# Who copies the stored tiles of y out of PSUM: ScalarE or VectorE

## The chip, the cores and the metric

The kernel runs on one core of one Trainium2 chip. The metric is the device time of one execution in microseconds; the median of the runs counts.

## The reference

x has 32 images of 512 channels and 56 x 56 = 3136 positions, in fp32. The block computes

```python
g   = group_norm(x, 32 groups)                 # per image, no affine
k   = conv[:, 0, 0][i + o]                     # 512 x 512, constant along anti-diagonals
y   = einsum('bchw,oc->bohw', g, k)            # a 1x1 convolution
out = x + relu(gamma * (y - mean(y)) / sqrt(var(y) + eps) + beta)   # mean, var per channel over all images
```

The mean and the variance run over all images, so nothing of the output can be made before all of x has been seen once.

## The kernel before

**Two passes.** The first pass (up to about 1540 us) reads x and gathers the statistics of y; the second reads x again, forms y anew and writes the output. The matrix products run in fp16: each operand is split in a high and a low half, and a product is three fp16 products added up in PSUM. The first pass takes the images one by one, in pairs (h = 0, 1): `window(j, h)` on each engine is one image, and the hardware loop runs two windows per turn, 14 turns, with a pair ahead of it and one behind it.

**Two ways to the variance.** An image has 7 chunks of 448 positions, in 5 units: 0 (two chunks), 1, 2, 3 (two chunks), 4. For units 0 and 3 (TURNED) g is transposed by the DMA and TensorE adds up its Gram matrix in three banks (L1049). For units 1, 2 and 4 (DIRECT, d = 0, 1, 2) y itself is formed in four banks, one bank for each tile of 128 channels (L1035 to L1037), and VectorE takes its statistics by `bn_stats` (count_y, L475). Three of these units of a pair, (h, d) = (0, 1), (0, 2) and (1, 2), are kept (KEPT): their y is copied into one of two slots of y_sb in SBUF and stored to DRAM, for the second pass.

**Rows and banks.** A unit of y has two rows, each of two tiles (places 0, 1 and 2, 3); row r of a window is d = r // 2. `both` forms the part that the two tiles of a row share, in the first one's bank; ScalarE's `seed` copies it to the other bank (L839); `low_and_high` adds to each and signals y_done. The next unit's `both` for the same place may start only when the bank has been read: `freed` waits for y_moved where the unit is kept, and for y_counted where not. So in an even image rows 2 to 5 are copied, in an odd one rows 4 and 5.

**The order on TensorE.** For each row r: both(r + 1), Gram blocks, low_and_high(r), Gram blocks. Both of row 4 waits for the banks of row 2, of row 5 for those of row 3; the next image's rows 0 and 1 wait for rows 4 and 5.

**The order on ScalarE.** Written out by hand in its `window`: normalise (L812), the high-half casts (make_hi, L827), the casts of x's sums (sum_hi, L832), the seeds, and the copies of y (keep_y, L854), each at a fixed place. Row 5's copies stand in the next window, behind sum_hi(2) and ahead of normalise(3).

**The order on VectorE.** In its `window`: low halves (make_lo, L463) of units 2, 3, 4, and of the next image's 0 and 1; between them the counting of x for the image after next (count_x, L418), the coefficients, and count_y for rows 0 to 5. count_y of a kept row waits for y_moved and counts the copy in SBUF.

**The others.** GpSimd makes the other part of the low halves (L748), the sums of x (L758) and their low halves (L764). SP issues all DMAs in one queue: for units 0 and 3 a transpose of the high half (L325), a load, a transpose of the low half (L335); for each unit a load of x (L295) once both parts of its low half are made; the stores of y (L301) behind units 0 and 2.

The lines that matter most:

```python
def freed(j, h, d, place):
    j0, h0, d0 = (j, h, d - 1) if d else (j + h - 1, 1 - h, DIRECTS - 1)
    if d0 in KEPT[h0]:
        return y_moved, kept(j0, h0, d0, place)
    return y_counted, TILES * (2 * j0 + h0) + CT * d0 + place + 1
```

Of the kernel before, what the change touches and what calls it, by code (L numbers as in the profile page):

```python
# [19 lines left out]
KEPT = ((1, 2), (2,))  # L20
# [12 lines left out]
def conv_block_kernel(nc, x, conv, gamma, beta, group_avg, out):  # L33
    B, C, S = x.shape
    CT = C // P
    NCH = 7
    N = S // NCH
# [6 lines left out]
    NSP = len(SPILLED)  # L44
    FORMED = [l for l in range(U) if l not in SPILLED]
    NF = len(FORMED)
    CH = CT // 2
    YS = 2
# [6 lines left out]
    ROWS = CH * DIRECTS  # L55
    TILES = CT * DIRECTS
# [3 lines left out]
    KEEPS = [(h, d) for h in range(2) for d in KEPT[h]]  # L60
# [17 lines left out]
    with ExitStack() as ctx:  # L78
        def sb(name, shape, dt=F32):
            return ctx.enter_context(nc.sbuf_tensor(name, shape, dt))  # L80

        def sem(name):
            return ctx.enter_context(nc.semaphore(name))
# [3 lines left out]
        y_sb = sb("y_sb", [P, YS, CT, N])  # L87
# [48 lines left out]
        y_stats = sb("y_stats", [P, 2, CT, DIRECTS, 6])  # L136
# [15 lines left out]
        banks = [ctx.enter_context(nc.psum_tensor(f"y_ps{i}", [P, 512], F32)) for i in range(CT)]  # L152
# [57 lines left out]
        y_done = sem("y_done")  # L210
        y_moved = sem("y_moved")
        y_counted = sem("y_counted")
        y_out = [sem(f"y_out_{i}") for i in range(YS)]
# [27 lines left out]
        ORDER = [0, 2, 1, 3]  # L241
# [14 lines left out]
        def keep_slot(h, d):  # L256
            return KEEPS.index((h, d)) % YS

        def kept(j, h, d, place):

            return CT * (NSP * j + KEEPS.index((h, d))) + place + 1
# [18 lines left out]
        def begins(j, h=0):  # L280
            return type(j) is int and j == 0 and h == 0

        def after(j, h):
            return j + (h + 1) // 2, 1 - h
# [116 lines left out]
        def _(dve):  # L401
            v = nc.vector
# [62 lines left out]

            def count_y(j, h, row):
                m, d = 2 * j + h, row // CH
                stored = d in KEPT[h]
                for place in range(2 * (row % CH), 2 * (row % CH) + 2):
                    ot, ps = ORDER[place], banks[place][:, 0:N]  # L470
                    if stored:
                        dve.wait_ge(y_moved, kept(j, h, d, place))
                    else:
                        dve.wait_ge(y_done, TILES * m + CT * d + place + 1)
                    v.bn_stats(y_stats[:, h, ot, d, :], y_sb[:, keep_slot(h, d), ot, :] if stored else ps).then_inc(y_counted, 1)  # L475

            def y_moments(m, h):
                dve.wait_ge(y_counted, TILES * (m + 1))
# [63 lines left out]
            def window(j, h, ahead=True, counted=True):  # L542
# [9 lines left out]
                if ahead:  # L552
                    deviations(m + 1)
                count_y(j, h, 0)

                make_lo(j, h, 3)
                if counted:
                    count_x(j + 1, h, 1)
                count_y(j, h, 1)

                if ahead:
                    coefficients(m + 1, h1)
                make_lo(j, h, 4)
                if counted:
                    count_x(j + 1, h, 4)
                count_y(j, h, 2)

                if ahead:
# [228 lines left out]
        def _(act):  # L797
            a = nc.scalar

            def std(image):  # L800
                act.wait_ge(var_ready, image + 1)
                a.activation(g_std[:, :], var_ps, ACT.Sqrt, bias=gn_eps[:, 0:1]).then_inc(std_ready, 1)

            def save_coefficients(j, h):
                act.wait_ge(coef_ready, 2 * j + h + 1)
                a.copy(coef_all[:, 2 * j + h], coef[:, h, 0:2]).then_inc(coef_saved, 1)

            def normalise(j, h, u):
                bias = 1 if u in DIRECT else 2
                for ct in range(CT):  # L810
                    xt = xbuf[:, h, ct, unit_cols(u)]
                    last = a.activation(xt, xt, ACT.Identity, bias=coef[:, h, bias, ct:ct + 1],  # L812
                                        scale=coef[:, h, 0, ct:ct + 1])
                last.then_inc(g_ready, 1)

            def make_hi(j, h, u):
                m, n = 2 * j + h, UNITS * (2 * j + h) + u
                if u in DIRECT:
                    if not begins(j, h):
                        act.wait_ge(y_done, TILES * (m - 1) + CT * (DIRECT.index(u) + 1))  # L820
                elif not (begins(j, h) and u == 0):
                    i = TURNED.index(u)
                    act.wait_ge(hi_turned[1 - i], 16 * (m + i))
                    act.wait_ge(lo_ready, n - (u - TURNED[0] if i else UNITS - TURNED[1]) + 1)
                    act.wait_ge(lo1_ready, n - (u - TURNED[0] if i else UNITS - TURNED[1]) + 1)
                act.wait_ge(g_ready, n + 1)
                a.copy(unit_split(u)[:, 0, 0:CT], xbuf[:, h, :, unit_cols(u)]).then_inc(hi_ready, 1)  # L827

            def sum_hi(j, h, u):
                m, d = 2 * j + h, DIRECT.index(u)  # L830
                act.wait_ge(x_sum_ready, DIRECTS * m + d + 1)
                a.copy(d_split[d][:, 0, CT:], x_sum[:, :, :]).then_inc(sum_hi_ready, 1)  # L832

            def seed(j, h, row):
                m, d, place = 2 * j + h, row // CH, 2 * (row % CH)
                act.wait_ge(both_done, ROWS * m + row + 1)
                if not (begins(j, h) and d == 0):
                    act.wait_ge(*freed(j, h, d, place + 1))
                a.copy(banks[place + 1][:, 0:N], banks[place][:, 0:N]).then_inc(seeded, 1)  # L839

            def keep_y(j, h, row):

                d, m = row // CH, 2 * j + h
                slot, first = keep_slot(h, d), type(j) is int and j == 0
                for place in range(2 * (row % CH), 2 * (row % CH) + 2):
                    act.wait_ge(y_done, TILES * m + CT * d + place + 1)
                    if place == 0:
                        k = KEEPS.index((h, d))
                        uses = [i for i in range(NSP) if i % YS == slot]
                        if uses[0] < k or not first:  # L850
                            act.wait_ge(y_out[slot], 16 * (len(uses) * j + uses.index(k)))
                            h0, d0 = KEEPS[k - YS if uses[0] < k else uses[-1]]
                            act.wait_ge(y_counted, TILES * (2 * j - (0 if uses[0] < k else 2) + h0) + CT * (d0 + 1))
                    a.copy(y_sb[:, slot, ORDER[place], :], banks[place][:, 0:N]).then_inc(y_moved, 1)  # L854

            def window(j, h, ahead=True):
                j1, h1 = after(j, h)

                sum_hi(j, h, 2)
                if not begins(j, h):  # L860
                    keep_y(j + h - 1, 1 - h, ROWS - 1)
                normalise(j, h, 3)
                seed(j, h, 1)
                make_hi(j, h, 3)

                normalise(j, h, 4)
                seed(j, h, 2)
                make_hi(j, h, 4)
                if ahead:
                    std(2 * j + h + 1)  # L870

                sum_hi(j, h, 4)
                if ahead:
                    save_coefficients(j1, h1)
                    normalise(j1, h1, 0)
                seed(j, h, 3)
                if ahead:
                    make_hi(j1, h1, 0)
                if 1 in KEPT[h]:
                    keep_y(j, h, 2)  # L880

                if ahead:
                    normalise(j1, h1, 1)
                else:
                    prepare2()
                seed(j, h, 4)
                if ahead:
                    make_hi(j1, h1, 1)

                if ahead:  # L890
                    sum_hi(j1, h1, 1)
                if 1 in KEPT[h]:
                    keep_y(j, h, 3)
                seed(j, h, 5)

                if ahead:
                    normalise(j1, h1, 2)
                keep_y(j, h, ROWS - 2)
                if ahead:
                    seed(j1, h1, 0)  # L900
                    make_hi(j1, h1, 2)
                else:
                    keep_y(j, h, ROWS - 1)

            def prepare2():
                act.wait_ge(coef_saved, B)
                for i in range(GRAMS):
                    act.wait_ge(hi_turned[i], 16 * B)
                    act.wait_ge(lo_turned[i], 16 * B)
                normalise_high2(0, 0, True)  # L910
# [83 lines left out]
            seed(0, 0, 0)  # L994
            make_hi(0, 0, 2)
            window(0, 0)
            window(0, 1)
            with act.Fori(1, PAIRS - 1) as j:
                window(j, 0)
# [195 lines left out]
```

## Time and profile before

| | us |
|---|---|
| median of 3 runs (lowest, highest) | 2830.12 (2829.53, 2831.98) |
| the profiled execution, its own time | 2828.45 |
| its span | 2826.6 |
| busy TensorE, ScalarE, VectorE, GpSimd | 2619.4, 2368.1, 2337.7, 1678.9 |
| mean granted clock of TensorE | 0.993 |

The span is that of the profiler's records; the execution took 1.85 us more. All durations below are from this execution. Busy time of TensorE is modelled, and its matmuls overlap: each shows its length in the pipeline, and the next starts before its end. A number in square brackets behind a timeline row is the time for which the engine was idle ahead of it, and who released it.

### The profile page before, as it was taken

How to read it: one execution, taken by the hardware profiler on the slowest of the kernel's cores; microseconds unless marked ns; L12 is line 12 of the kernel's file. 1: busy time of each engine (PE TensorE's matmuls, PEld its weight loads, DVE VectorE, ACT ScalarE, POOL GpSimd, SP SyncE). 2: the span in 40 equal slices, each digit the busy share in tenths (PEclk: the TensorE clock that was granted, in tenths of full speed). 3: DMA queues.
4: the chain of work that ended last, by engine and by line, in shares of the span. 5: the costliest groups of instructions: out<-in, count | busy, mean ns of one | idle time of the engine just before them, and what ended most of it. 6: DMA issues, size and time to landing. Idle time of an engine off the chain costs nothing.

```text
span 2826.6 us, 42574 instructions
## 1 busy us (share of the span) xinstructions
PE 2619.4 (93%) x14468; PEld 1414.4 (50%) x14468; DVE 2337.7 (83%) x4039; ACT 2368.1 (84%) x2978; POOL 1678.9 (59%) x772
## 2 busy tenths in 40 slices
PE   2999999999999999999999999999999999999998
PEld 0555555555555555555555444444444444444444
DVE  7776767777777767777755999999999999999998
ACT  4777777787877777777874999999999999999997
POOL 3666666666667666666563655565556555555554
PEclk9999999999999999999999999999999999999999
DMA  8999998999989898999994599999999999999997
GB/s 282 254 242 260 243 264 242 256 247 242 261 248 255 240 265 239 263 243 250 253 243 141 221 352 355 374 351 365 362 352 354 348 348 359 381 357 368 358 351 281
DMA packets 701095, 824.68 MB, mean 292 GB/s; under 512 B 472240, under 2 KB 560432, under 8 KB 700976
## 3 DMA queue, kind: packets, MB, share of 16 engines
q1 hardware_dynamic: 700976, 823.19, 90.7%
q8 instruction: 63, 1.03, 0.1%
q14 instruction: 56, 0.46, 0.0%
HBM read 456.13 MB, written 249.56 MB: 250 GB/s over the span
## 4 chain that ended last, share of the span: by engine, by line
ACT 26%; issue 26%; POOL 19%; DMA 12%; PE 11%; DVE 5%; SPq 1%; POOLq 0%; ACTq 0%; DVEq 0%
DMA arena<-arena 8%; ACT arena L944 8%; POOL arena L748 8%; POOL arena L758 5%; ACT arena L925 5%; POOL arena L788 4%; DMA y_sb<-y_scratch 3%; ACT y_ps L951 3%; ACT g_ps L951 3%; ACT arena L939 3%; ACT xbuf L812 2%; POOL arena L764 2%; DVE arena L665 2%; PE y_ps L1035 1%; PE y_ps L1037 1%
## 5 line engine op out<-in xcount | busy, mean ns | idle before, releaser
L748 POOL TENSOR_TENSOR arena<-xbuf,arena 128x896 f16<-128x896 f32 x224 | 548.8, 2462 | 384.0 <-ACT arena L827 371.1
L1049 PE MATMUL g_ps<-arena 128*128 128x256 f16 (+2 forms) x4480 | 768.2, 322 | 7.2 <-DMA arena<-arena 7.2
L788 POOL TENSOR_TENSOR arena<-arena 128x896 f16<-128x896 f32 x176 | 415.1, 2358 | 538.5 <-DVE arena L665 538.5
L1049 PEld LDWEIGHTS g_ps<-arena 128*128 128x128 f16 x4480 | 439.6, 98 | 338.2 <-issue 22.3
L812 ACT ACTIVATE xbuf<-xbuf,coef 128x448 f32<-128x448 f32 (+1 forms) x640 | 530.1, 901 | 0.0
L1035 PE MATMUL y_ps<-arena,d_hi 128*128 128x448 f16 x1472 | 520.3, 353 | 0.0
L1037 PE MATMUL y_ps<-arena,d_lo 128*128 128x448 f16 x1472 | 520.3, 353 | 0.0
L1036 PE MATMUL y_ps<-arena,d_hi 128*128 128x448 f16 x1472 | 520.3, 353 | 0.0
L418 DVE BATCH_NORM_STATS2 x_stats<-xbuf 128x6 f32<-128x448 f32 x896 | 488.2, 609 | 9.2 <-DMA xbuf<-x 9.2
L463 DVE TENSOR_TENSOR arena<-xbuf,arena 128x896 f16<-128x896 f32 (+1 forms) x160 | 297.9, 1862 | 113.4 <-ACT arena L827 104.5
L827 ACT CAST arena<-xbuf 128x1792 f16<-128x1792 f32 (+1 forms) x160 | 364.5, 2278 | 0.1
L785 POOL TENSOR_TENSOR arena<-arena 128x896 f16<-128x896 f32 x176 | 332.9, 1891 | 31.5 <-ACT arena L939 31.4
L475 DVE BATCH_NORM_STATS2 y_stats<-y_sb 128x6 f32<-128x448 f32 x192 | 114.9, 619 | 270.9 <-ACT y_sb L854 269.4
L944 ACT CAST arena<-arena 128x1792 f16<-128x1792 f32 x176 | 296.2, 1683 | 0.0
L925 ACT ACTIVATE arena<-xbuf,coef 128x448 f32<-128x448 f32 x352 | 249.7, 763 | 44.6 <-POOL arena L788 43.5
L764 POOL TENSOR_TENSOR arena<-arena 128x896 f16<-128x896 f32 x96 | 181.2, 1888 | 170.7 <-ACT arena L832 170.7
L832 ACT CAST arena<-arena 128x896 f16<-128x896 f32 x96 | 90.1, 939 | 188.4 <-POOL arena L758 188.4
L951 ACT ACTIVATE y_ps<-y_ps,bn_b,bn_a 128x448 f32<-128x448 f32 x352 | 244.3, 694 | 2.4 <-PE y_ps L1037 2.3
L758 POOL TENSOR_TENSOR arena<-xbuf 128x896 f32<-128x896 f32 x96 | 215.0, 2240 | 7.4 <-ACT xbuf L812 7.4
L1035 PE MATMUL g_ps<-arena,d_hi 128*128 128x448 f16 x528 | 186.4, 353 | 35.4 <-DVE y_ps L673 35.4
L681 DVE TENSOR_TENSOR xbuf<-y_ps,xbuf 128x448 f32<-128x448 f32 x352 | 217.1, 617 | 1.0 <-ACT y_ps L951 1.0
L1037 PEld LDWEIGHTS y_ps<-arena,d_lo 128*128 128x128 f16 x1472 | 144.3, 98 | 135.6 <-issue 1.7
(123 smaller groups left out, 4764.9 us busy)
## 6 DMA issues: line engine op xcount, KB each, us to landing
xbuf<-x SPq DMA_DIRECT2D x154, 1792.0 KB, 12.0
out<-xbuf SPq DMA_DIRECT2D x96, 1792.0 KB, 13.4
xbuf<-x SPq DMA_DIRECT2D x140, 896.0 KB, 5.9
y_scratch<-y_sb SPq DMA_DIRECT2D x48, 896.0 KB, 7.9
y_sb<-y_scratch SPq DMA_DIRECT2D x32, 896.0 KB, 17.1
out<-xbuf SPq DMA_DIRECT2D x32, 896.0 KB, 9.6
arena<-y_scratch SPq DMA_DIRECT2D x16, 896.0 KB, 18.9
arena<-arena SPq DMA_TRANSPOSE x128, 8.8
```

The source lines that it names most:

```text
L418: last = v.bn_stats(x_stats[:, h, ct, k, :], xbuf[:, h, ct, cols(k)])
L748: last = p.tensor_tensor(at[:, 1, ct:ct + step], xbuf[:, h, ct:ct + step, unit_cols(u)], at[:, 0, ct:ct + step], ALU.subtract)
L788: p.tensor_tensor(split[:, (NF * j + r) % SPLITS, 1, CH:CT], g2[:, (NF * j + r) % 2, CH:], split[:, (NF * j + r) % SPLITS, 0, CH:CT], ALU. ...
L812: last = a.activation(xt, xt, ACT.Identity, bias=coef[:, h, bias, ct:ct + 1], scale=coef[:, h, 0, ct:ct + 1])
L827: a.copy(unit_split(u)[:, 0, 0:CT], xbuf[:, h, :, unit_cols(u)]).then_inc(hi_ready, 1)
L925: last = a.activation(g2[:, (NF * j + r) % 2, ct, :], xbuf[:, h, ct, cols(k)], ACT.Identity, bias=coef[:, h, 1, ct:ct + 1], scale=coef[:, ...
L944: a.copy(split[:, (NF * j + r) % SPLITS, 0, 0:CT], g2[:, (NF * j + r) % 2]).then_inc(hi2_ready, 1)
L951: a.activation(ps, ps, ACT.Relu, bias=bn_b[:, ot:ot + 1], scale=bn_a[:, ot:ot + 1]).then_inc(relu_ready, 1)
L1035: t.matmul(ps, w[0][:, tile], hi, start=(c == 0 and not add), stop=False, skip_group_check=add)
L1036: t.matmul(ps, w[0][:, tile], lo, start=False, stop=False, skip_group_check=add)
L1037: last = t.matmul(ps, w[1][:, tile], hi, start=False, stop=(c == CH - 1), skip_group_check=add)
L1049: return t.matmul(out, left, right, start=start, stop=False, skip_group_check=True)
```

## The change

VectorE makes the copies of the kept tiles, right ahead of their counting, and ScalarE makes none. A row's two copies come first, then its two counts. The waits for a free slot of y_sb (the store of its last content, and the count of it) move along to VectorE. On ScalarE the copies go from their four places in the window and from the end of the last one; the rest of its order stands.

```diff
             def count_y(j, h, row):
                 m, d = 2 * j + h, row // CH
-                stored = d in KEPT[h]
-                for place in range(2 * (row % CH), 2 * (row % CH) + 2):
-                    ot, ps = ORDER[place], banks[place][:, 0:N]
-                    if stored:
+                places = range(2 * (row % CH), 2 * (row % CH) + 2)
+                if d in KEPT[h]:
+                    keep_y(j, h, d, places)
+                for place in places:
+                    ot, source = ORDER[place], banks[place][:, 0:N]
+                    if d in KEPT[h]:
                         dve.wait_ge(y_moved, kept(j, h, d, place))
+                        source = y_sb[:, keep_slot(h, d), ot, :]
                     else:
                         dve.wait_ge(y_done, TILES * m + CT * d + place + 1)
-                    v.bn_stats(y_stats[:, h, ot, d, :], y_sb[:, keep_slot(h, d), ot, :] if stored else ps).then_inc(y_counted, 1)
+                    v.bn_stats(y_stats[:, h, ot, d, :], source).then_inc(y_counted, 1)
+
+            def keep_y(j, h, d, places):
+                m, k, slot = 2 * j + h, KEEPS.index((h, d)), keep_slot(h, d)
+                uses = [i for i in range(NSP) if i % YS == slot]
+                if places[0] == 0 and (uses[0] < k or not (type(j) is int and j == 0)):
+                    dve.wait_ge(y_out[slot], 16 * (len(uses) * j + uses.index(k)))
+                    h0, d0 = KEEPS[k - YS if uses[0] < k else uses[-1]]
+                    dve.wait_ge(y_counted, TILES * (2 * j - (0 if uses[0] < k else 2) + h0) + CT * (d0 + 1))
+                for place in places:
+                    dve.wait_ge(y_done, TILES * m + CT * d + place + 1)
+                    v.tensor_copy(y_sb[:, slot, ORDER[place], :], banks[place][:, 0:N]).then_inc(y_moved, 1)
...
             (ScalarE)
-            def keep_y(j, h, row):
...
             def window(j, h, ahead=True):
                 j1, h1 = after(j, h)
                 sum_hi(j, h, 2)
-                if not begins(j, h):
-                    keep_y(j + h - 1, 1 - h, ROWS - 1)
                 normalise(j, h, 3)
...
                     make_hi(j1, h1, 0)
-                if 1 in KEPT[h]:
-                    keep_y(j, h, 2)
...
                     sum_hi(j1, h1, 1)
-                if 1 in KEPT[h]:
-                    keep_y(j, h, 3)
                 seed(j, h, 5)
                 if ahead:
                     normalise(j1, h1, 2)
-                keep_y(j, h, ROWS - 2)
-                if ahead:
                     seed(j1, h1, 0)
                     make_hi(j1, h1, 2)
-                else:
-                    keep_y(j, h, ROWS - 1)
```

## Rows read from the trace of the kernel before

**Rows 1.** Windows, one turn: PE, PEld, DVE, ACT, POOL busy (x); clock, DMA share, GB/s.

```profile
851.90:943.30 91.40, 86.12 (x507) 48.96 (x506) 67.02 (x137) 71.30 (x84) 58.63 (x27) 1.00 0.93 251
```

**Rows 2.** The waits of the first pass: us in total, times, longest.

```profile
DVE y_stats L475 <- ACT y_sb L854: 269.4, 117, 8.2
...
PE y_ps L1035 <- ACT y_sb L854: 63.4, 45, 2.1
...
PE g_ps L1049 <- DMA arena<-arena: 7.2, 15, 1.0
```

**Rows 3.** TensorE's timeline: start, us, engine, line, what, [idle before it].

```profile
882.94 1.74 PE L1049 MATMUL g_ps<-arena 128*128 128x512 f16 x10
884.52 0.35 PE L1035 MATMUL y_ps<-arena,w_hi 128*128 128x448 f16 x1
884.71 0.35 PE L1036 MATMUL y_ps<-arena,w_hi 128*128 128x448 f16 x1
...
902.87 3.31 PE L1049 MATMUL g_ps<-arena 128*128 128x512 f16 x20
908.21 0.36 PE L1035 MATMUL y_ps<-arena,w_hi 128*128 128x448 f16 x1 [2.04 <-ACT y_sb L854]
...
916.81 0.36 PE L1035 MATMUL y_ps<-arena,w_hi 128*128 128x448 f16 x1 [1.88 <-ACT y_sb L854]
...
923.37 0.35 PE L1035 MATMUL y_ps<-arena,w_hi 128*128 128x448 f16 x1
```

**Rows 4.** ScalarE's timeline over the same stretch.

```profile
879.84 0.94 ACT L832 CAST arena<-arena 128x896 f16<-128x896 f32 x1
...
883.57 4.21 ACT L812 ACTIVATE xbuf<-xbuf,coef 128x896 f32<-128x896 f32 x4
...
888.14 3.17 ACT L827 CAST arena<-xbuf 128x3584 f16<-128x3584 f32 x1
...
907.63 0.95 ACT L854 COPY y_sb<-y_ps 128x448 f32<-128x448 f32 x2
...
916.23 0.96 ACT L854 COPY y_sb<-y_ps 128x448 f32<-128x448 f32 x2
```

**Rows 5.** VectorE's timeline over the same stretch.

```profile
881.83 0.94 DVE L428 BATCH_NORM_AGGREGATE x_mv<-x_stats 128x2 f32<-128x42 f32 x4
...
891.35 2.02 DVE L463 TENSOR_TENSOR arena<-xbuf,arena 128x1792 f16<-128x1792 f32 x1 [1.40 <-ACT arena L827]
...
899.88 2.19 DVE L418 BATCH_NORM_STATS2 x_stats<-xbuf 128x6 f32<-128x448 f32 x4
...
911.49 2.19 DVE L418 BATCH_NORM_STATS2 x_stats<-xbuf 128x6 f32<-128x448 f32 x4
```

**Rows 6.** VectorE's copies from PSUM to SBUF, between the passes: busy us, mean ns.

```profile
L495 DVE COPY y_sb<-g_ps 128x384 f32<-128x384 f32 x1 | 0.5, 548 | 0.0
...
L495 DVE COPY y_sb<-g_ps 128x256 f32<-128x256 f32 x1 | 0.4, 415 | 0.0
```

**Rows 7.** GpSimd's timeline over the same stretch.

```profile
891.40 5.57 POOL L748 TENSOR_TENSOR arena<-xbuf,arena 128x896 f16<-128x896 f32 x2 [6.80 <-ACT arena L827]
...
916.40 1.88 POOL L764 TENSOR_TENSOR arena<-arena 128x896 f16<-128x896 f32 x1 [1.05 <-ACT arena L832]
```

**Rows 8.** SP's queue over the same stretch, and the landing time of L335's transposes.

```profile
885.99 0.50 SPq L301 DMA_DIRECT2D y_scratch<-y_sb  x1
...
897.48 7.94 SPq L335 DMA_TRANSPOSE arena<-arena  x1
```

```profile
DMA to landing us min/median/max: 9.9/10.2/10.5
```

**Rows 9.** Windows of three short stretches (columns as in rows 1).

```profile
883.00:884.00 1.00, 1.00 (x7) 0.52 (x6) 0.55 (x2) 0.86 (x2) 1.00 (x1) 1.00 0.00 0
885.50:891.30 5.80, 5.80 (x35) 3.32 (x34) 4.26 (x16) 5.80 (x6) 0.00 (x0) 1.00 0.73 216
893.00:897.00 4.00, 4.00 (x25) 2.19 (x23) 3.93 (x10) 3.14 (x5) 4.00 (x3) 1.00 1.29 194
```

More of the change, by code:

```diff
@@ L839, in seed @@
                 a.copy(banks[place + 1][:, 0:N], banks[place][:, 0:N]).then_inc(seeded, 1)
-            def keep_y(j, h, row):
[L843 to L854, printed above, removed]
             def window(j, h, ahead=True):
```

## The prediction

> **What bounds the kernel now.** The change touches the first pass alone, so I read that pass first. The windows of one turn of its steady loop (two images) say that 91.4 us hold 86.12 us of busy TensorE, 71.30 of ScalarE and 67.02 of VectorE, at a granted clock of 1.00 and a DMA share of 0.93 [rows 1]. TensorE is the bound; the question is what its 5.3 us of idle time per turn are.
>
> The list of waits for the whole first pass answers: TensorE idles 63.4 us, in 45 places, for ScalarE's copy of y out of PSUM (L854), and 7.2 us, in 15 places, for the transposing DMA. VectorE waits 269.4 us for the same copies [rows 2]. That is three places for each of 15 pairs of images. TensorE's timeline shows the two long ones, where row 4 waits for row 2's banks and row 5 for row 3's: 2.04 us ahead of the product at 908.21 and 1.88 at 916.81 [rows 3]; the third is behind row 4 of the odd image. Each costs somewhat more than it shows: without a wait the next product starts 0.16 us before the modelled end of the one ahead (882.94 + 1.74 against 884.52) [rows 3]. So the stalls cost 63.4 + 45 x 0.17 = 71 us.
>
> Why is the copy late? ScalarE's timeline: row 2's tiles are copied at 907.63, although the Gram products behind them started at 902.87, because normalise and the 3.2 us cast stand ahead in its queue. Row 3's are copied at 916.23 [rows 3, 4]. VectorE is free by then: its count of x ended at 899.88 + 2.19 = 902.07, the next at 911.49 + 2.19 = 913.68, and it only waited [rows 5].
>
> **The change, part by part.** *Removed from ScalarE:* 12 copies per turn (192 in all), and the waits for the products ahead of them. Row 5's copies hold up normalise(3), which started at 883.57, though ScalarE had finished the cast before them at 879.84 + 0.94 = 880.78 [rows 4].
>
> *Added to VectorE:* the same 12 copies. No PSUM-to-SBUF copy of 448 columns is in the trace; 384 columns take 0.55 us and 256 take 0.41 [rows 6], so 448 take 0.548 + 64 x 0.133/128 = 0.62 us. VectorE's instructions overlap a little: four counts of x over as many columns take 2.19 us, 0.55 each [rows 5], and I take the same 0.55 for a copy in line. That is 12 x 0.55 = 6.6 us per turn, and VectorE's busy time goes from 67 to 73.6 us of some 86: it fits. The instructions are not on TensorE's path as long as they start when the tile is ready. Bounds: 0 on the path, and 0.62 for each of the tile pairs TensorE waits on.
>
> *Row 2* (even images): VectorE is free at 902.07. The products end at 902.87 + 0.16 = 903.0, those of the first tile six products of 0.19 earlier, at 901.9, so the tiles are out at 902.7 and 903.7. TensorE wants the bank at 902.87 + 3.31 - 0.17 = 906.01 [rows 3, 5]. The 2.04 us stall goes. *Row 3:* all is 2.2 us earlier on TensorE, which wants the bank at 912.7. VectorE first has to subtract the low half (waiting for ScalarE's cast) and count x. ScalarE's chain moves up by 2 us (below), so the cast is done near 905.7, the subtraction near 907.9, the count at 910.1, the first copy at 910.8: 1.9 us to spare. This stall goes too. *Row 4:* it is like row 2 in both images; the third stall goes. *The moved wait:* VectorE now waits at rows 2 and 4 for the slot's last store too, with its low halves and counts queued behind. That store is issued at 885.99 [rows 8], 16 us ahead of the copy at 902; nothing. *Row 5:* TensorE wants the bank at 884.52. VectorE's aggregation ends at 881.83 + 0.94 = 882.77 [rows 5], the first copy at 883.4, the second at 883.9: 1.1 us to spare for the first.
>
> *What VectorE does later:* it now copies two tiles and then counts them. For row 5 the count ends at about 884.9 instead of 884.3, so its part of the next low half, the load behind it on SP's queue, and the store's successor move by 0.6 us. At this place the DMA engines idle (share 0.00 at 883 to 884) [rows 9], so the delay costs nothing by itself, but it pushes the load and the store of y (885.99) [rows 8] towards the transposes.
>
> *What ScalarE does earlier:* normalise(3), 4.2 us, can run from 880.8 to 885.0 and no longer stands between the product and the seed. The seed then waits for the product (884.52 + 6 x 0.19 = 885.65), 0.5 us; the cast takes 3.17 and ends at 889.3 instead of 888.14 + 3.17 = 891.3: 2.0 us earlier against TensorE [rows 3, 4].
>
> *The ring of the other engines.* From this cast on the rest follows in a fixed order: GpSimd's two low halves 5.57 us (891.40), its sum, ScalarE's cast, normalise(0), seed and cast, GpSimd again, down to the low half of the sum that ends at 916.40 + 1.88 = 918.28 [rows 7]. That is 27.0 us from 891.3. In the new schedule it ends at 889.3 + 27.0 = 916.3. TensorE, with 2.2 + 2.05 us less stall, wants it at 923.37 - 4.2 = 919.2 [rows 3]. 2.9 us are spare. So neither ScalarE nor GpSimd takes over.
>
> *The transposes.* The low-half transpose is issued at 897.48, 6.2 us after the cast, and lands 10.2 us after (9.9 to 10.5) [rows 8]: 16.4 us in all, so at 889.3 + 16.4 = 905.7 in the new schedule. TensorE wants it behind the product of row 4, six times 0.19 long: at 906.01 + 1.13 = 907.1, for a start of the window at 885.65. 1.4 us are spare, if nothing else is in flight. But the load and the store issued around 886 to 886.6 need about 5.8 us (share 0.73 from 885.50 to 891.30) [rows 9], and the first transpose now starts 2 us earlier, into them. If all of that overlap (up to 3 us) is passed on, TensorE waits 1.5 us in every image; if none is, the 7.2 us of DMA waits go as well. I take 0.6 us in 31 images, 18.6 us, against 7.2 + 15 x 0.17 = 9.8 now: a loss of 8.8 us. The value is my choice between the ends, nearest to the rows that exist, which show half a microsecond where the transpose was late.
>
> *The end of the pass:* the last tiles are copied, then counted, on one engine: two copies and two counts in line instead of a pipeline of two engines, about 0.6 us more before the variance, once.
>
> **Sum.** -71.1 + 8.8 + 0.6 = -61.7 us. The profiled execution took 2828.45 us, 1.7 under the median of 2830.12. 2828.45 - 61.7 = 2766.8; on the median 2768.4.
>
> **A rule against the trace.** VectorE and GpSimd hinder each other here: two GpSimd subtractions that start with VectorE's two-source one take 5.57 us where one alone takes 1.88, so 1.8 us more than 3.76, about VectorE's 2.02 [rows 5, 7]. If the new copies did the same, each would hold GpSimd's ring by 0.55 us. Up to 4 copies behind the cast of an even image could fall on GpSimd's busy stretches, 2.2 us, still under the 2.9 spare; the sum stays, and I give it no more than a share of rival 2's chance. The Trainium skill (SBUF — State Buffer, § Who interferes with whom) says that a VectorE instruction with at most one SBUF input, outside the two-port modes, does not contend with GpSimd; by that rule copies whose source is in PSUM leave GpSimd's ring alone, and this share of the chance would be nothing.
>
> **Rivals.**
> 1. *The DMA becomes the bound.* The share is 0.93 already, and a turn of 87 us would need nearly all of that. For it: the transposes' 1.4 us slack and the overlap above. Against: the share is above 1 (1.29) while a transpose runs [rows 9], so it is no ceiling, and each image has a stretch with none, as from 883 to 884. Worked out: 1.5 + 0.17 us of wait in 31 images, 52 us, less 9.8: 42 of the 71 lost, 2830.1 - 71.1 + 42 + 0.6 = 2801.6. Chance 0.18.
> 2. *VectorE comes late, slower than before.* It serves its queue in order, so a copy stands behind low halves that wait for ScalarE's cast or the transpose. Place: rows 5 and 3. Decides once VectorE is more than 1.1 us late at row 5 in each image; the stall then repeats 32 times. To undo the gain it must cost more than 71/32 = 2.2 us per image, so a lateness of 3.3 us. A lateness of 4 gives 2.9 x 32 = 93 - 71 = 22 us more, 2852. For it: the extra 6.6 us per turn and the order. Against: the 269.4 us it waits now [rows 2]. With GpSimd blocked by the copies, the same end. Chance 0.06.
> 3. *No change.* The stalls go, but a ring of other engines holds the period. Adding 27.0, the product 1.1, seed 0.5, two casts 2.6, normalise 4.2, seed and cast 3.6 gives 39.0 us for an image, against TensorE's 43: the ring has 4 us to spare. Chance 0.03. 2830.
> 4. *The change doesn't do what it says*, in that the copies are placed where the tile is still late (VectorE behind the count of x), and half of the stalls stay: 2830 - 35 = 2795. Chance 0.05, taken with the first.
>
> **How the numbers follow.** The forecast case has 0.68, rival 1 0.18, rival 4 0.05, rival 3 0.03, rival 2 0.06. What a measurement of this kernel can tell from no change is about 0.2%, 5.7 us. Faster: 0.68 + 0.18 + 0.05 = 0.91; same 0.03; slower 0.06. Low end: all stalls and all DMA waits gone, 2830.1 - 71.1 - 9.8 = 2749. High end: rival 1, 2801.6, and 3 us for what its lateness does to the copies behind it: 2805. This leaves out rivals 2 and 3 and a little of the tails.
>
> **What would show it.** In the changed profile: no wait of TensorE for a copy into y_sb, or under 10 us of them; a turn of the loop of 87 to 88 us; L854 gone and a copy line on VectorE with 192 instructions of 0.62 us; ScalarE's cast of unit 3 starting 0.5 us after the product rather than 2.5; VectorE busy 2338 + 192 x 0.55 = 2444 us. Wrong if TensorE's idle time for the transposing DMA grows past 30 us (rival 1), if it waits for VectorE's copies or counts by more than 30 us (rivals 2, 4), or if the second pass, from 1640 us on in the old trace, changes length by more than a few microseconds.

## The result and the profile after

The changed kernel takes 2743.18 us in the median of 4 runs (2741.51 to 2744.91), against 2830.21 us for the kernel before on the same chip (4 runs). The ratio is 0.9686, with a 95% interval of 0.9675 to 0.9698: faster by 87 us. The forecast was 2768.4 us, with a range down to 2749: right in direction and in the mechanism of the gain, but the gain was 87 us and not 62, and the time lies 6 us below the range.

The gain lies in the first pass. The windows of one turn of its loop after the change, with the columns of [rows 1]:

```profile
754.60:840.20 85.60, 85.60 (x506) 49.11 (x504) 74.02 (x149) 65.68 (x73) 58.77 (x26) 1.00 0.98 268
```

A turn takes 85.6 us instead of 91.4, and TensorE is busy for all of it: 5.8 us less in each of 15 turns is the 87. ScalarE has lost 5.6 us of work and VectorE gained 7.0; the DMA share has gone from 0.93 to 0.98. The second pass is as long as it was; the windows that hold it in the kernel before and in the changed one are both 1286 us long:

```profile
1540.00:2826.00 1286.00, 1209.00 (x6326) 614.60 (x6324) 1234.97 (x1811) 1219.89 (x1626) 737.12 (x350) 1.00 0.89 343
```

```profile
1453.00:2739.00 1286.00, 1210.24 (x6324) 615.29 (x6324) 1233.42 (x1809) 1218.80 (x1625) 736.79 (x350) 0.99 0.89 343
```

The list of waits of the changed kernel (us in total, times, longest), in answer to [rows 2]:

```profile
POOL arena L763 <- DMA arena<-arena: 129.9, 30, 6.0
...
DVE y_sb L490 <- PE y_ps L1027: 90.6, 112, 5.3
DVE arena L463 <- DMA arena<-arena: 72.9, 30, 3.8
```

```profile
PE g_ps L1039 <- DMA arena<-arena: 0.7, 2, 0.5
```

TensorE waits for no copy of y at all. VectorE's copies (L490) wait for TensorE, not the other way round, and the waits for the transposing DMA have gone from 7.2 to 0.7 us. What is late next is also to be seen: in 30 places each, GpSimd and VectorE now wait for the transpose of the low half, where they had waited for ScalarE's cast.

VectorE's timeline in the same turn: start, us, line, what, [idle before it].

```profile
767.08 0.62 DVE L490 COPY y_sb<-y_ps 128x448 f32<-128x448 f32 x1 [1.06 <-PE y_ps L1027]
768.22 0.62 DVE L490 COPY y_sb<-y_ps 128x448 f32<-128x448 f32 x1 [0.51 <-PE y_ps L1027]
768.76 1.14 DVE L478 BATCH_NORM_STATS2 y_stats<-y_sb 128x6 f32<-128x448 f32 x2
771.82 2.03 DVE L463 TENSOR_TENSOR arena<-xbuf,arena 128x1792 f16<-128x1792 f32 x1 [1.92 <-DMA arena<-arena]
...
775.88 1.14 DVE L490 COPY y_sb<-y_ps 128x448 f32<-128x448 f32 x2
...
789.87 0.62 DVE L490 COPY y_sb<-y_ps 128x448 f32<-128x448 f32 x1
791.01 0.62 DVE L490 COPY y_sb<-y_ps 128x448 f32<-128x448 f32 x1 [0.51 <-PE y_ps L1027]
```

A copy takes 0.62 us, as worked out. Row 2's copy (767.08) stands ready 1.06 us before the tile is out; row 3's (775.88) and row 5's first (789.87) start when VectorE gets to them. GpSimd in the same turn, and the rows of VectorE that lie beside these two:

```profile
763.25 2.40 POOL L779 TENSOR_TENSOR arena<-arena 128x896 f16<-128x896 f32 x1 [1.05 <-ACT arena L847]
...
782.38 1.90 POOL L763 TENSOR_TENSOR arena<-xbuf,arena 128x896 f16<-128x896 f32 x1
```

```profile
762.81 1.09 DVE L463 TENSOR_TENSOR arena<-xbuf,arena 128x896 f16<-128x896 f32 x1
...
782.47 1.13 DVE L490 COPY y_sb<-y_ps 128x448 f32<-128x448 f32 x2
```

The one at 782.38 has two copies within it and takes 1.90 us, what one takes alone (1.88) [rows 7]. In the first pass 117 single GpSimd operations (L763, L779) lie beside copies for 0.3 us or more, and each takes 1.88 to 1.90 us. Of the 44 that lie beside VectorE's two-source subtraction (L463) instead, 42 take longer, 2.38 to 3.74 us. So VectorE's copies do not hold GpSimd up; its subtractions do.

ScalarE and SP at the turn of the image, in answer to [rows 4, 8]:

```profile
793.79 0.52 ACT L854 COPY y_ps<-y_ps 128x448 f32<-128x448 f32 x1 [1.04 <-PE y_ps L1027]
794.21 3.18 ACT L842 CAST arena<-xbuf 128x3584 f16<-128x3584 f32 x1
```

```profile
797.42 5.86 SPq L325 DMA_TRANSPOSE arena<-arena  x1
803.37 0.53 SPq L295 DMA_DIRECT2D xbuf<-x  x1
803.96 8.34 SPq L335 DMA_TRANSPOSE arena<-arena  x1
```

The seed now waits for the product, and the cast ends at 797.39, 3.9 us after TensorE's product of row 1 (792.38 + 6 x 0.19 = 793.5) where it took 5.7. The forecast had 3.65.

### The profile page after: what moved, and what is told of

It reads as the page before. It is cut to its first block, busy times and chain, and to the rows that moved or that the text cites. A ratio compares the mean times of both kernels' runs of the same rounds, so it can differ in the third digit from the quotient of the medians.

```text
span 2739.6 us, 42602 instructions
## 1 busy us (share of the span) xinstructions
PE 2603.9 (95%) x14468; PEld 1414.0 (52%) x14468; DVE 2446.4 (89%) x4231; ACT 2278.3 (83%) x2786; POOL 1679.2 (61%) x772
## 3 DMA queue, kind: packets, MB, share of 16 engines
q8 instruction: 63, 1.03, 0.1%
## 4 chain that ended last, share of the span: by engine, by line
PE 59%; ACT 23%; DVE 5%; issue 4%; DMA 4%; POOL 4%; SPq 1%; ACTq 0%; DVEq 0%
PE g_ps L1039 25%; PE y_ps L1025 9%; PE y_ps L1027 9%; PE y_ps L1026 9%; ACT arena L934 8%; ACT arena L915 5%; POOL arena L803 4%; DMA y_sb<-y_scratch 3%; ACT y_ps L941 3%; ACT g_ps L941 3%; ACT arena L929 2%; PE g_ps L1025 2%; PE g_ps L1027 2%; PE g_ps L1026 2%; DVE arena L680 2%
## 5 line engine op out<-in xcount | busy, mean ns | idle before, releaser
L803 POOL TENSOR_TENSOR arena<-arena 128x896 f16<-128x896 f32 x176 | 414.9, 2357 | 550.7 <-DVE arena L680 550.7
L763 POOL TENSOR_TENSOR arena<-xbuf,arena 128x896 f16<-128x896 f32 x224 | 534.5, 2398 | 337.4 <-ACT arena L842 207.5
L463 DVE TENSOR_TENSOR arena<-xbuf,arena 128x896 f16<-128x896 f32 (+1 forms) x160 | 303.3, 1896 | 78.5 <-DMA arena<-arena 72.9
L800 POOL TENSOR_TENSOR arena<-arena 128x896 f16<-128x896 f32 x176 | 332.7, 1890 | 23.2 <-ACT arena L929 23.0
L779 POOL TENSOR_TENSOR arena<-arena 128x896 f16<-128x896 f32 x96 | 196.6, 2048 | 133.4 <-ACT arena L847 133.4
L847 ACT CAST arena<-arena 128x896 f16<-128x896 f32 x96 | 90.1, 939 | 224.8 <-POOL arena L773 224.8
L1025 PEld LDWEIGHTS y_ps<-arena,d_hi 128*128 128x128 f16 x1472 | 149.7, 102 | 119.6 <-issue 1.9
```

Source lines behind the costliest of these rows:

```text
L763: last = p.tensor_tensor(at[:, 1, ct:ct + step], xbuf[:, h, ct:ct + step, unit_cols(u)], at[:, 0, ct:ct + step], ALU.subtract)
L803: p.tensor_tensor(split[:, (NF * j + r) % SPLITS, 1, CH:CT], g2[:, (NF * j + r) % 2, CH:], split[:, (NF * j + r) % SPLITS, 0, CH:CT], ALU. ...
L1025: t.matmul(ps, w[0][:, tile], hi, start=(c == 0 and not add), stop=False, skip_group_check=add)
```

## The experiments

Medians in us, of 4 executions each (2 for e6, 6 for e7); "before" is the kernel before, timed on the same chip together with the run, and the ratio is that of the two. Where a text adds "the tails", it counts 0.16 or 0.17 us more per wait, since without one the next product starts that much before the modelled end of the one ahead.

| run | median | before | ratio, 95% interval | a turn of the loop |
|---|---|---|---|---|
| the changed kernel | 2743.2 | 2830.2 | 0.9686 (0.9675 to 0.9698) | 85.6 |
| e1, VectorE copies rows 2, 3 | 2778.5 | 2835.1 | 0.9794 (0.9777 to 0.9812) | 88.1 |
| e2, VectorE copies rows 4, 5 | 2798.9 | 2835.1 | 0.9881 (0.9854 to 0.9908) | 88.8 |
| e3, VectorE copies row 5 | 2815.5 | 2835.1 | 0.9934 (0.9914 to 0.9955) | 89.1 to 91.4 |
| e4, ScalarE copies, earlier places | 2774.0 | 2835.1 | 0.9782 (0.9764 to 0.9800) | 87.7 |
| e5, one extra count per copy | 2775.6 | 2832.0 | 0.9796 (0.9772 to 0.9819) | 87.6 |
| e6, two extra counts per copy | 2886.1 | 2832.0 | 1.0184 (1.0155 to 1.0212) | 95.5 |
| e7, y stored twice | 2820.4 | 2832.0 | 0.9953 (0.9935 to 0.9971) | 90.3 |
| e8, e4 with row 5 on VectorE | 2752.2 | 2832.0 | 0.9707 (0.9685 to 0.9729) | 86.2 |
| e9, an extra count at row 5 only | 2757.6 | 2831.9 | 0.9732 (0.9708 to 0.9755) | 86.7 |
| e10, two extra at rows 2 to 4 | 2786.4 | 2831.9 | 0.9831 (0.9805 to 0.9857) | 88.1 to 90.1 |

**Which rows bring the gain (e1, e2, e3).** The changed kernel, with ScalarE's keep_y back at its old places for the rows that are not in DVE_ROWS = (2, 3), (4, 5) or (5,).

```diff
-                if d in KEPT[h]:
+                if d in KEPT[h] and row in DVE_ROWS:
                     keep_y(j, h, d, places)
...
             (ScalarE)
+            def keep_y(j, h, row):
+                if row in DVE_ROWS:
+                    return
...
```

> VectorE copies rows 2 and 3 of the even image only; rows 4 and 5 stay with ScalarE. Theory A (row 5's copies, ahead of normalise(3) in ScalarE's queue, set the pace of the ring of the other engines; VectorE merely has free time): the stalls at rows 2 and 3 go, 2.2 + 2.05 us in each of 15 pairs, 64 us, but the cast of unit 3 still ends 5.7 us after the product, so the low-half transpose lands late in both images and TensorE waits for the DMA some 0.6 us in each, 9 to 18 us in all: about 2776 us. Theory B (every stall belongs to its own copy and nothing else): 64 us gained, 2766, and the stall of row 4 and the DMA's 0.5 us unchanged.

> VectorE copies rows 4 and 5 only; rows 2 and 3 stay with ScalarE. Theory A: the cast of unit 3 ends 2 us earlier, so all of ScalarE's later places move up by 2 us against TensorE. Row 2's stall shrinks from 2.2 to some 0.3 us, row 3's stays near 1.9, row 4's and the DMA's go: 3.8 us per pair, 57 us, 2773. Theory B: only row 4's stall (1.2 us per pair) and a part of the DMA's go, 18 to 25 us, 2805 to 2812.

> VectorE copies row 5 only. Theory A: ScalarE is freed of the wait for TensorE ahead of normalise(3), and everything behind it comes 2 us earlier, row 4's copy of the odd image too: nearly the same as with rows 4 and 5, 50 to 57 us gained, 2773 to 2780. Theory B: there is no stall of TensorE at row 5, so nothing is gained: 2825 to 2830.

In e1, 57 us are gained; theory A had 54 (2776), theory B 64. The waits:

```profile
PE g_ps L1067 <- DMA arena<-arena: 15.5, 30, 0.9
PE y_ps L1053 <- ACT y_sb L872: 14.1, 18, 1.1
```

The stalls at rows 2 and 3 are gone, row 4's is left, and TensorE waits for the transpose in every image, 30 times instead of 15, 15.5 us instead of 7.2, which theory B did not have. So theory A holds here: as long as the cast of unit 3 is late, the transposes eat a part of what the copies give.

In e2, 36 us are gained, between the two theories' figures. TensorE's timeline:

```profile
805.84 0.36 PE L1053 MATMUL y_ps<-arena,w_hi 128*128 128x448 f16 x1 [2.71 <-ACT y_sb L872]
```

Row 2's stall is gone, without its copy having been moved: ScalarE comes earlier, as theory A says. But row 3's has grown from 1.88 to 2.71 us. Its copy stands behind a cast that waits for GpSimd's sum, so it moved up less than TensorE did. In e3 the same stall is 2.95 us, and only 20 us are gained where theory A promised 50: what row 5 gives at one place is for the most part lost at the next. Theory B, which gave nothing, is as wrong. Rows 2 and 3 bring 57 us and rows 4 and 5 bring 36, together 93; the whole change brings 87. So the parts add up to within 6 us, and neither is the key to the other, although a stall can move from one row to the next within a part.

**The engine or the place (e4, e8).** The kernel before, with ScalarE's copies moved within its order; e8 does the same and has VectorE copy row 5.

```diff
                 seed(j, h, 3)
-                if ahead:
-                    make_hi(j1, h1, 0)
                 if 1 in KEPT[h]:
                     keep_y(j, h, 2)
+                if ahead:
+                    make_hi(j1, h1, 0)
...
                 seed(j, h, 4)
+                if 1 in KEPT[h]:
+                    keep_y(j, h, 3)
                 if ahead:
                     make_hi(j1, h1, 1)
...
-                if 1 in KEPT[h]:
-                    keep_y(j, h, 3)
                 seed(j, h, 5)
+                keep_y(j, h, ROWS - 2)
                 if ahead:
                     normalise(j1, h1, 2)
-                keep_y(j, h, ROWS - 2)
```

> ScalarE keeps all copies, but rows 2, 3 and 4 are copied earlier in its order: ahead of the cast of unit 0, of unit 1, and of normalise(2). If the place in the queue makes the stalls and not the engine, they all but go, while the cast of unit 3 comes as late as before (row 5's copies stay ahead of normalise(3)) and the DMA waits grow to some 0.7 us per image: 60 us gained, about 2768. If the engine matters (ScalarE has no room for the copies), later casts hold up GpSimd's ring and less than 25 us are gained: above 2805.

> ScalarE copies rows 2, 3 and 4 at the early places of the run before, VectorE copies row 5 only. Theory: the change has two parts, a copy that comes when the tile is out (place in a queue, either engine can do it) and a ScalarE that no longer waits for TensorE ahead of normalise(3). With both, TensorE is busy all the time again: 2743 to 2752. If it takes VectorE for rows 2 to 4 as well (ScalarE's copies ahead of the casts delay GpSimd's ring), the DMA waits of the early-places run stay: 2765 to 2775.

e4 gains 61 us without VectorE. Its waits:

```profile
PE g_ps L1049 <- DMA arena<-arena: 17.3, 29, 1.3
...
PE y_ps L1035 <- DVE y_stats L475: 5.6, 28, 0.2
```

No wait for a copy is left. What is left is the transpose, since row 5's copies still stand ahead of normalise(3), and 0.2 us per image for VectorE's count of row 0. e8 takes the waits for the transpose away but for one of 1.3 us, and comes to 2752 us, 0.5 us per turn above the changed kernel. So most of the change is the place in a queue at which the tiles are taken out. In the orders tried, the other engine is needed only at row 5, where ScalarE would have to wait for TensorE; another place for ScalarE's copies of row 5 was not tried.

The intervals of e8's ratio and the changed kernel's overlap, but the traces show where the 0.5 us lie. The first row is e8's list of waits, then come GpSimd and VectorE in e8, then VectorE in the changed kernel:

```profile
PE y_ps L1053 <- DVE y_stats L479: 5.5, 28, 0.2
```

```profile
623.99 1.89 POOL L764 TENSOR_TENSOR arena<-xbuf,arena 128x896 f16<-128x896 f32 x1
```

```profile
625.50 1.33 DVE L464 TENSOR_TENSOR arena<-xbuf,arena 128x896 f16<-128x896 f32 x1
```

```profile
792.61 1.07 DVE L463 TENSOR_TENSOR arena<-xbuf,arena 128x896 f16<-128x896 f32 x1
```

The product of row 2 waits for the count of row 0, as in e4. That count stands behind VectorE's subtraction of a low half, which takes 1.33 us instead of 1.07 where a GpSimd subtraction (to 625.88) still runs as it starts: 0.26 us in each image, two images per turn. In the first pass this subtraction takes 1.32 to 1.34 us 32 times in e8; in the changed kernel it takes 1.07 or 1.08 us 33 times.

**How much later VectorE may come (e5, e6, e9, e10).** The changed kernel with n counts of the same bank ahead of each copy, their results unused: n is 1 in e5 and 2 in e6; in e9 it is 1 at row 5 and 0 elsewhere, in e10 2 at rows 2 to 4 and 0 at row 5.

```diff
+                    for i in range(n):
+                        v.bn_stats(spare[:, k, place, i, :], banks[place][:, 0:N])
                     v.tensor_copy(y_sb[:, slot, ORDER[place], :], banks[place][:, 0:N]).then_inc(y_moved, 1)
```

> The changed kernel, with one more bn_stats of the same bank (0.62 us, its result unused) ahead of each copy: 192 in all, VectorE 6.6 us busier per pair of images. Theory A (VectorE's slack lies at rows 2 to 4 and is used up around rows 5 and 0, where the changed kernel's product of row 2 already waits 0.17 us for VectorE's count of row 0): row 5's two extra ones shift that count by 1.08 us, so TensorE waits about 1.05 us in each of 31 images, 33 us: 2776. Theory B (VectorE is busy for 74 of 85.6 us, so 6.6 more hide): 2743 to 2748.

> Two such extra bn_stats ahead of each copy, VectorE 13 us busier per pair (87 of 85.6 if nothing else changed). Theory A: the shift at row 5 is 2.16 us, so 2.1 us in 31 images, 66 us, and row 3's copy now only just makes it: 2810 to 2820. Theory B (throughput alone): 1.5 to 2 us per pair, 2766 to 2775.

> The changed kernel with one extra bn_stats ahead of each copy of row 5 only (64 in all). Theory A (the lateness that costs is that of VectorE between row 5 and the count of row 0): all of the cost of the run with 192 extra ones, 32 us: 2773 to 2777. Theory B (VectorE's load counts, wherever it is): a third of it, 11 us, 2754.

> The changed kernel with two extra bn_stats ahead of each copy of rows 2, 3 and 4 (256 in all, 9.2 us of VectorE per pair), none at row 5. Theory A: rows 2 and 4 find VectorE waiting for the products and its slack there takes them; only row 3's copy comes 2 us later than its 1.3 us of slack, a stall of 0 to 1.5 us in the even image: 2743 to 2766. Theory B: 2.7 times the cost of e9's load: 2770 to 2800.

e5 costs 32 us, as theory A said. Its wait is not for a copy but for the count of row 0, which frees the bank for row 2's product:

```profile
PE y_ps L1028 <- DVE y_stats L479: 28.2, 29, 1.6
```

In e6 the same wait is larger, and the copies join in; the time is above that of the kernel before:

```profile
PE y_ps L1028 <- DVE y_stats L479: 63.9, 29, 2.2
PE y_ps L1028 <- DVE y_sb L493: 35.1, 46, 1.2
```

```profile
200.00:1380.00 1180.00, 1096.55 (x6261) 614.82 (x6260) 1077.22 (x2134) 825.99 (x897) 730.29 (x324) 0.98 0.89 242
```

That is 99 us of waits, 112 with the tails, where 143 us were lost. The granted clock of this stretch is 0.98 where the changed kernel has 1.00: in 17 places up to 1410 us it is 0.50 for about 3 us, at some 1.7 us each (worked out below) 29 us more, 141 in all. Expected were 67 to 77 us more. So the rival that ends slower exists: it takes 13 us more of VectorE per pair, twice the change's own work.

e9 and e10 were to show that the lateness counts at row 5 alone. That theory fell; both came out nearer to what theory B said. e9 costs 14 us and not 32:

```profile
PE y_ps L1028 <- DVE y_stats L479: 13.7, 29, 0.7
```

Half of the shift is taken up by the 0.51 us for which row 5's second copy waited anyway (791.01 above). And e10, with nothing extra at row 5, costs 43 us:

```profile
PE y_ps L1028 <- DVE y_stats L479: 26.3, 29, 1.1
PE y_ps L1028 <- DVE y_sb L493: 9.3, 15, 0.9
```

The wait is again the count of row 0. Row 4's extra work is carried on through the eight counts of x and row 5, since between row 4 and row 0 VectorE has no idle time but such half microseconds. The slack of an in-order engine ends at its next idle place, wherever the work was put in. By load, as theory B of e9 and e10 has it, an extra count costs 0.17 us in e5, 0.23 in e9, 0.17 in e10 and 0.37 in e6: no count of 0.55 us in line is paid for in full, none is hidden, and with two per copy the price doubles. In e9, and for 26.3 of e10's 35.6 us, the wait is still the one at row 0.

**How near the DMA is (e7).** The changed kernel with a second store of each kept unit, to a spare tensor; the counts of y_out doubled.

```diff
                 sp.dma_start(y_v[j][KEEPS.index((h, d))], y_sb[:, slot]).then_inc(y_out[slot], 16)
+                sp.dma_start(y_spare_v[j][KEEPS.index((h, d))], y_sb[:, slot]).then_inc(y_out[slot], 16)
```

> The changed kernel, with each kept unit of y stored a second time, to a spare tensor in DRAM: 2.7 MB more per pair of images, which is about 7.5 us of DMA time at 350 GB/s. Theory D (the DMA is the next bound right behind TensorE: its share is 0.98 to 1.00 in the loop): the pair grows by 5 to 7.5 us, 75 to 110 us in all, 2820 to 2850. Theory N (a share near 1 is no ceiling and the transposes keep their 0.6 us): under 15 us, below 2758.

77 us more, theory D. The waits and the windows of the loop:

```profile
PE g_ps L1042 <- DMA arena<-arena: 58.0, 30, 3.0
```

```profile
200.00:1380.00 1180.00, 1132.34 (x6583) 642.83 (x6581) 971.89 (x1937) 858.20 (x941) 761.72 (x340) 0.99 1.01 284
```

The DMA share stands at 1.01 and TensorE waits for the transposes, 58 us, 63 with the tails; nine stretches of 0.50 granted clock add some 15, 78 in all against 77 measured. So rival 1 was near: 4.8 us per pair of images for 2.7 MB more. The changed kernel runs close under this limit, with 0.98 in its turn. How much of the lateness comes from the DMA engines and how much from the order of SP's queue, which issues the second stores (0.42 us each) ahead of transposes, e7 does not separate.

## Why the prediction was off

*Right:* TensorE is the bound; its idle time came from copies that stood late in ScalarE's queue; VectorE had the time; all stalls for copies go; a copy takes 0.62 us; VectorE's busy time is 2446.4 us against 2444; the cast of unit 3 ends 1.8 us earlier against TensorE (forecast: 2.0); GpSimd's ring has time to spare; the second pass does not change. Expected was a turn of 87 to 88 us, though, and it is 85.6.

*The term that was mis-sized most: the transposes, +8.8 us.* I took 0.6 us of wait in each of 31 images, "nearest to the rows that exist". Measured are 0.7 us in all, in two places. The overlap of the first transpose with the load and the store of y was real, but it cost little. The times from issue to landing of L325, before and after, and of L335 after (for before: [rows 8]):

```profile
DMA to landing us min/median/max: 6.2/6.7/8.0
```

```profile
DMA to landing us min/median/max: 6.1/7.6/9.6
```

```profile
DMA to landing us min/median/max: 9.8/10.5/11.8
```

0.9 us of the possible 3 were passed on to the transpose of the high half and 0.3 to that of the low half. The issue of the latter waited for GpSimd before (891.40 + 5.57 = 896.97 [rows 7]); now SP issues L325 for 5.86 us and is done at 803.28, GpSimd at 797.47 + 5.52 = 802.99, so it is issued 6.6 us after the cast instead of 6.2. Issued at 803.96, it lands at about 814.5, by the median of 10.5; TensorE starts the Gram products that want it at 815.07. The slack was 0.6 us instead of 1.4, and it held. So this term should have been -9 instead of +8.8: 18 us of the 25.

*The second: the stalls, 71.1 us.* I took the sum of the list of waits, 63.4 us in 45 places [rows 2]. The timeline of one turn, which I had read too, has 2.04 + 1.88 + 1.03 = 4.95 us, with 3 x 0.16 for the tails 5.4 (the 1.03 is the wait behind row 4 of the odd image), and 15 such turns are 81. I did not hold the two against each other. The turn's idle time [rows 1] had said so too: 15 x 5.28 = 79 us, where the two lists have 63.4 + 7.2 = 70.6. The missing 10 us are in the timeline of another turn of the kernel before:

```profile
727.01 2.99 PE L1049 MATMUL g_ps<-arena 128*128 128x512 f16 x10
...
734.04 0.36 PE L1035 MATMUL y_ps<-arena,w_hi 128*128 128x448 f16 x1 [0.20 <-ACT y_sb L854]
```

The product of row 5 starts 8.61 us after that of row 4 (725.43), as it does in the turn of [rows 3] (8.60), but its wait is 0.20 us and not 1.88, and the ten Gram products on the way take 2.99 us where they take 1.74 at 882.94 [rows 3]. The weight loads on the way are spaced out, with gaps for "issue":

```profile
727.87 0.15 PEld L1049 LDWEIGHTS g_ps<-arena 128*128 128x128 f16 x1 [0.28 <-issue]
728.29 0.15 PEld L1049 LDWEIGHTS g_ps<-arena 128*128 128x128 f16 x1 [0.28 <-issue]
```

The windows of the stretches before, in and behind these gaps say why:

```profile
722.00:725.40 3.40, 1.39 (x10) 0.69 (x7) 0.00 (x0) 3.40 (x3) 0.36 (x1) 1.00 1.14 240
726.20:729.20 3.00, 3.00 (x9) 1.22 (x8) 3.00 (x3) 3.00 (x6) 3.00 (x2) 0.50 1.17 291
729.70:732.00 2.30, 2.30 (x15) 1.27 (x14) 1.22 (x3) 0.77 (x1) 2.30 (x2) 1.00 0.95 177
```

Behind the stall of 2.04 us the granted clock is 0.50, that is 1.2 GHz instead of 2.4, for about 3 us. The work done at half speed costs 1.7 us (1.88 - 0.20), which in this kernel come out of the next stall: the clock cost nothing here, but it hid a stall from the list. Six of the 15 turns show such gaps behind row 2's stall: 6 x 1.7 = 10 us. With the stalls and their cover gone, both are gained. This gives 81.5 + 9.8 - 3, where the 3 us are the new small wait of row 2's product for the count of row 0 (0.1 us in each image) and the 0.7 for the DMA: 88, against 87 measured. It is this term that put the time outside the range: the low end, 2749, had all waits for the transposes gone already, but counted 71.1 us of stalls; with 81 it would have been 2739.

*The end of the pass, +0.6 us:* TensorE's wait for the summed Gram matrix is 2.5 us instead of 2.3. Nothing to measure.

*Rivals.* Rival 1 (the DMA) was near, as e7 shows, but it did not come in: the gain stopped at TensorE being busy throughout. Rival 2 (VectorE late) exists (e6), but I had its place wrong: not the copies of rows 5 and 3 are the first to hold TensorE up but the count of row 0 behind them. The first 0.1 us of it per image are in the changed kernel already. My 1.1 us of slack at row 5 did not look at what stands behind row 5 in the queue. Rival 3's ring has room, as said. The rule on GpSimd and VectorE that the prediction set against the trace holds here for the copies, by the 117 operations above.

## What to carry to other kernels

Add up a stall from the timeline of one turn as well as from the list of waits, and trust neither until they agree: a clock at half behind one stall can stand where the next stall would be. When one engine's copies are late, ask first for their place in its queue (e4 gained 61 of the 87 us without another engine), and move to another engine the one that would make its queue wait for the bound engine. And look for the slack of the engine that takes the work on at the next place where it idles, not where the work is put.

## What was not expected of the hardware

The clock fell to 0.50 behind stalls of 2 to 3 us, though TensorE had been busy before (for 29 us ahead of the stall that ends at 725.43), and only in some turns. In e3, behind a stall of 2.95 us, ten Gram products took 3.30 us instead of 1.74, with no later stall to hide it:

```profile
815.77 0.36 PE L1053 MATMUL y_ps<-arena,w_hi 128*128 128x448 f16 x1 [2.95 <-ACT y_sb L872]
...
816.94 3.30 PE L1067 MATMUL g_ps<-arena 128*128 128x512 f16 x10
```

```profile
817.00:820.20 3.20, 3.20 (x12) 1.56 (x11) 3.20 (x5) 2.94 (x5) 2.94 (x2) 0.50 1.09 317
820.50:823.00 2.50, 2.50 (x15) 1.27 (x13) 0.63 (x1) 0.89 (x2) 2.06 (x1) 1.00 1.27 345
```

Its turns took 89.1 to 91.4 us, and such a stretch stood in 7 places of its first pass. In e2, with stalls of 2.45 to 2.91 us at the same row, it stood behind one in the loop. The Trainium skill (TensorE: Matmul & The Clock Gate, Part 1: The HAM clock gate) tells of a clock gate with two levels, 1.2 GHz for an idle TensorE and 2.4 GHz for a busy one; these rows agree with the two levels. Why one turn shows it and the next, with the same stall, does not, no run here tells.
